# Graph layers on one core: the sums of gathered groups at block 9.8m+10 of a stretch, the last one in the next stretch, in place of block 9.5m+5

## The chip, the cores and the metric

The kernel runs on one core of one Trainium2 chip. The metric is device microseconds (us) of one execution, and a kernel's time is the median of its runs. One execution of the kernel before was recorded by the hardware profiler; all rows below come from that one.

## The reference, cut to what matters

There are 12,500 nodes with 64 features and 200,000 edges, each from node `src` to node `dst`, sorted by `dst`. A first network runs a small MLP over every edge in both directions and normalises the result. Then come two layers of the same form, and the change is in these alone:

```python
def _sage_layer(x, src, dst, deg_inv, Wl, bl, Wr):
    agg = jax.ops.segment_sum(x[src], dst, num_segments=n) * deg_inv
    h = agg @ Wl.T + bl + x @ Wr.T
    norm = jnp.maximum(jnp.linalg.norm(h, axis=-1, keepdims=True), EPS)
    return jax.nn.relu(h / norm)
h = _sage_layer(x, src, dst, deg_inv, Wl0, bl0, Wr0)
h = _sage_layer(h, src, dst, deg_inv, Wl1, bl1, Wr1)
```

What costs time in a layer is `segment_sum(x[src], dst)`: for each edge the row of its source is added to the sum of its destination.

## The kernel before, in words

The edges are cut into groups of 512 (`GROUP`), four tiles of 128. A layer sums these groups in two ways side by side. Most groups (240, in 16 stretches of 15) go the dense way: for a stretch of 15 groups, whose destinations lie within 512 nodes, and for each of the 98 blocks of 128 source nodes, TensorE (PE) multiplies 0/1 matrices. `rows_of(t)` (line 1522) picks the block's rows by source with `at_src`, ScalarE (ACT) casts the result to bf16 (line 1503), and `apply(t)` (lines 1536 and 1538) adds them at their destinations with `at_dst` into two accumulating banks. A step t is one block of one stretch, 16 x 98 steps in a layer; the bank sets alternate from stretch to stretch.

The other 10 groups of a stretch (`POOLG` = 10, m = 0 to 9) go the gathered way: GpSimd (POOL) issues four indirect DMAs per group (line 1390), each fetching 128 rows from DRAM into the group's own slot of `gb`. VectorE (DVE) makes the group's 0/1 matrix `oneh` (`compare`, line 1439), PE multiplies the two in eight short matmuls (`sums`, line 1548) into one of two alternating banks, and DVE adds the 64x64 result to `acc` (`add_sums`, through `add_window`, line 1446).

The order on each engine is written out by hand and is fixed. On PE, after `apply` of step t, `sums(i, m)` follows where t is block TAKE[m] of stretch i. It waits for the group's matrix, for the bank's previous addition, and for the landing of the four gathers. On DVE, block b issues, in this order: the comparison for a group where b is TAKE[m] - 5; every 7 blocks the source matrices (`sources`, line 1421); the destination matrix of 8 blocks ahead (`destinations(t + LEAD)`, line 1428), which waits until PE has applied the one 14 steps older; at block 4 the three wide additions of the stretch before (`add_dense`, line 1446, 64x512, the third after ACT copied the middle piece, line 1499); and at TAKE[m] + 2 the addition of group m, which waits for PE's sum. On POOL each gather waits for a count of destination matrices made: gather q of group m for block (4m + q) x 98/40 - 4 of its stretch, never below its first, plus one. It also waits until its buffer's last sum, a stretch ago, is done. SyncE loads lane numbers (`laneb`).

After the last stretch come three things: the last wide additions, a loop for groups that did not fit their window, and a stage that turns the sums into the next node rows.

Of the kernel before, what the change touches and what calls it, by code (L numbers as in the profile page):

```python
# [37 lines left out]
BLOCKS = -(-N // P)  # L38
NP = BLOCKS * P
SBG = 15  # L40
SBS = 16
# [3 lines left out]
POOLG = 10  # L45
# [32 lines left out]
def build(nc, x, src, dst, ea, W1f, b1f, W2f, b2f, W1p, b1p, W2p, b2p, Wc1, bc1, Wc2, bc2,  # L78
# [11 lines left out]
    with ctx:  # L90
# [1204 lines left out]

        ONE_SLOT = [0, 1, 2, 3] * 2 + [0, 1]
        SUM_SLOT = [0, 1] * 5
        TAKE = [19 * m // 2 + 5 for m in range(POOLG)]

        def before(slots_, m):  # L1300

            same = [k for k in range(POOLG) if slots_[k] == slots_[m]]
            at = same.index(m)
            return same[at - 1] - (POOLG if at == 0 else 0)
# [3 lines left out]
        for layer in range(2):  # L1308
# [45 lines left out]
            def psG(slot):  # L1354
                return bank[6 + slot][0:D, 0:W]
# [7 lines left out]
            with nc.Block() as block:  # L1363
# [31 lines left out]
                def _(dve):  # L1395
                    def indices(i):
                        dve.tensor_copy(nidx[:, i % 2, :, :], src_i[:, POOLG * i + PEG:POOLG * i + PEG + POOLG, :]).then_inc(t_nidx, 1)
# [19 lines left out]
                    def sources(k):  # L1417
                        dve.wait_ge(t_ln[k % 3], 16 * (k // 3 + 1))
                        if k >= 2:
                            dve.wait_ge(t_A, RING * (k - 1))  # L1420
                        dve.tensor_scalar(at_src[:, k % 2, :, :], laneb[:, k % 3, :, :], lane1[:, 0:1], None,  # L1421
                                          ALU.is_equal).then_inc(t_src, 1)

                    def destinations(t):
                        if t >= DR:
                            dve.wait_ge(t_ap, t - DR + 1)
                        b = t % BLOCKS
                        dve.tensor_scalar(at_dst[:, t % DR, :], iota16[:, :], metaf[:, b:b + 1], None,  # L1428
                                          ALU.is_equal).then_inc(t_at, 1)

                    def places_of(i):
                        if i >= 1:
                            dve.wait_ge(t_at, BLOCKS * i)
                        dve.tensor_copy(metaf[:, :], meta[:, i, 1, :]).then_inc(t_metaf, 1)
                        dve.wait_ge(t_metaf, i + 1)

                    def compare(i, m):
                        dve.wait_ge(t_S, POOLG * i + (before(ONE_SLOT, m) + 1 + POOLG))
                        dve.tensor_tensor(oneh[:, ONE_SLOT[m], :, :], window_b,
                                          rel[:, POOLG * i + PEG + m, :].unsqueeze(2).to_broadcast([P, TILES, W]),  # L1440
                                          ALU.is_equal).then_inc(t_one, 1)

                    def add_window(at, ps_v, width, i, n):
                        dve.wait_ge(t_acc, ADDS * i + (n + ADDS))
                        v = acc[0:D, bass.DynSlice(at, width)]
                        dve.tensor_tensor(v, v, ps_v, ALU.add).then_inc(t_acc, 1)

                    def add_sums(i, m):
                        at = dve.value_load(base_i[0:1, POOLG * i + PEG + m:POOLG * i + PEG + m + 1], min_val=0, max_val=N)
                        dve.wait_ge(t_S, POOLG * i + (m + 1 + POOLG))  # L1450
                        add_window(at, psG(SUM_SLOT[m]), W, i, m)

                    def add_dense(i):
                        at = dve.value_load(base_i[0:1, SBG * i:SBG * i + 1], min_val=0, max_val=N)
                        dve.wait_ge(t_ap, BLOCKS * i + BLOCKS)
                        add_window(at, psL[i % 2][0:D, :], SPAN, i, POOLG)
                        add_window(at, psHM[i % 2][0:D, :], SPAN, i, POOLG + 1)
                        dve.wait_ge(t_ms, i + 2)
                        add_window(at, midsum[:, :], SPAN, i, POOLG + 2)
# [5 lines left out]
                    for i in range(SBS):  # L1465
                        for b in range(BLOCKS):
                            t = BLOCKS * i + b
                            for m in range(POOLG):
                                if b == TAKE[m] - 5:
                                    compare(i, m)  # L1470
                            if t % RING == 0 and t // RING + 1 < CHUNKED:
                                sources(t // RING + 1)
                            if b + LEAD == BLOCKS and i + 1 < SBS:
                                places_of(i + 1)
                            if t + LEAD < STEPS:
                                destinations(t + LEAD)
                            if b == MID and i >= 1:
                                add_dense(i - 1)
                            for m in range(POOLG):
                                if b == TAKE[m] + 2:  # L1480
                                    add_sums(i, m)
                            if b == INDEXED and i < SBS - 1:
                                indices(i + 1)
                    add_dense(SBS - 1)

                @block.scalar
# [22 lines left out]
                @block.tensor  # L1509
                def _(pe):  # L1510
                    pe.sem_inc(t_S, POOLG)

                    def rows_of(t):
                        b = t % BLOCKS
                        j = t // 2
                        if t % RING == 0:
                            pe.wait_ge(t_src, t // RING + 1)
                        if t < BLOCKS and b % XB == 0:
                            pe.wait_ge(t_x, b // XB + 1)
                        if t % 2 == 0 and j >= AR:  # L1520
                            pe.wait_ge(t_cp, j - AR + 1)
                        pe.matmul(psA[j % AR][:, (t % 2) * PW:(t % 2 + 1) * PW], at_src[:, (t // RING) % 2, t % RING, :],  # L1522
                                  pieces[:, b, :], start=True, stop=True).then_inc(t_A, 1)

                    def apply(t):
                        i, b = t // BLOCKS, t % BLOCKS
                        j = t // 2
                        if t % 2 == 0:
                            pe.wait_ge(t_cp, j + 1)
                        if t == 0:  # L1530
                            pe.wait_ge(t_pad, 1)
                        pe.wait_ge(t_at, t + 1)
                        if b == 0 and i >= 2:
                            pe.wait_ge(t_acc, ADDS * (i - 1) + ADDS - 1)
                            pe.wait_ge(t_ms, i)
                        pe.matmul(psHM[i % 2][:, :], rows16[:, j % AR, t % 2, 0:2 * D], at_dst[:, t % DR, :],  # L1536
                                  start=(b == 0), stop=(b == BLOCKS - 1))
                        pe.matmul(psL[i % 2][:, :], rows16[:, j % AR, t % 2, 2 * D:4 * D], at_dst[:, t % DR, :],  # L1538
                                  start=(b == 0), stop=(b == BLOCKS - 1)).then_inc(t_ap, 1)

                    def sums(i, m):
                        pe.wait_ge(t_one, POOLG * i + (m + 1))
                        k = before(SUM_SLOT, m)
                        pe.wait_ge(t_acc, ADDS * i + ((k + 1 + ADDS) if k >= 0 else (k + POOLG + 1)))
                        pe.wait_ge(t_gat[m], 64 * i + 64)
                        pe.sem_inc(t_open2, 1)
                        for q in range(TILES):
                            last = pe.matmul(psG(SUM_SLOT[m]), gb1[:, m, q, :], oneh[:, ONE_SLOT[m], q, :],
                                             start=(q == 0), stop=(q == TILES - 1))
                        last.then_inc(t_S, 1)  # L1550

                    for j in range(STEPS // 2 + 1):
                        if j < STEPS // 2:
                            rows_of(2 * j)
                            rows_of(2 * j + 1)
                        if j >= 1:
                            for t in (2 * j - 2, 2 * j - 1):
                                apply(t)
                                for m in range(POOLG):
                                    if t % BLOCKS == TAKE[m]:  # L1560
                                        sums(t // BLOCKS, m)
            clear(edge_sems)

            with nc.Fori(0, passes) as r:
# [271 lines left out]
```

## Time and profile before

| | us |
|---|---|
| median of 3 runs | 7807.69 (7802.81 to 7816.76) |
| the profiled execution | 7803.06 |
| its span, first to last instruction | 7801.2 |
| PE busy in it | 6822.2 (87%) |
| POOL busy in it | 5814.2 (75%) |
| DVE busy in it | 4517.2 (58%) |
| first layer's pass over the groups | about 5479 to 6483 |
| second layer's pass | about 6613 to 7630 |

An engine is counted as busy while an instruction runs on it; waits, branches and the issue of plain DMAs are not. An indirect DMA does occupy POOL, since that engine writes its descriptors. Matmuls overlap, so a busy PE says that work was in it. "Idle before" is the time for which the engine stood before the instruction of the row, and the name behind the arrow is what ended it. "issue" means that nothing the profile shows was waited for.

### The profile page before, as it was taken

Reading aid. Unit: us, or ns where it says so; the run is one execution under the profiler, and the core shown is the slowest. Engines: PE = TensorE matmul, PEld = TensorE weight load, DVE = VectorE, ACT = ScalarE, POOL = GpSimd, SP = SyncE. Lnnn points to the kernel's source line nnn. Section 1 sums busy time; section 2 is a strip of 40 time slices with the busy share of each in tenths; the row PEclk is TensorE's granted clock in tenths of the full one; section 3 lists DMA queues with packets and bytes.
Section 4 is the critical chain, followed back from the end, with each engine's and each line's share of the span. In section 5 each row is a group of like instructions: output and inputs, shape, how many; then the busy total and the mean of one; then the engine's idle time right before and its main releaser. Section 6 shows DMA issues by size and latency. Waiting matters only on the chain. (4 is left out here: it accounts for less than half of the span.)

```text
span 7801.2 us, 143006 instructions
## 1 busy us (share of the span) xinstructions
PE 6822.2 (87%) x40496; PEld 5320.5 (68%) x40496; DVE 4517.2 (58%) x17274; ACT 2235.7 (29%) x4908; POOL 5814.2 (75%) x4690
## 2 busy tenths in 40 slices
PE   5998889899898999998988888988899996999993
PEld 4777778787777778877877777766445554554552
DVE  5777777777777777533333333333666664666663
ACT  2222222222222222222222222224334334333333
POOL 5888888888888888888888888852677774777773
PEclk7777777767777766767677766666999996999995
DMA  4333333333333333222222222222323234232242
GB/s 130 34 34 34 34 34 34 34 34 34 34 34 33 34 34 34 31 27 28 27 27 27 27 27 27 27 58 82 78 72 77 73 74 70 74 74 72 74 72 52
DMA packets 716773, 374.08 MB, mean 48 GB/s; under 512 B 550947, under 2 KB 666947, under 8 KB 716209
## 3 DMA queue, kind: packets, MB, share of 16 engines
q0 software_dynamic: 319648, 158.18, 20.1%
q1 hardware_dynamic: 394399, 210.89, 10.7%
q8 instruction: 123, 2.02, 0.1%
q10 hardware_dynamic: 2482, 2.00, 0.1%
q14 instruction: 121, 0.99, 0.0%
HBM read 289.60 MB, written 81.09 MB: 48 GB/s over the span
## 5 line engine op out<-in xcount | busy, mean ns | idle before, releaser
L666 POOL DMA_INDIRECT future<-sbuf,sidx x1564 | 2496.7, 1596 | 485.3 <-issue 456.2
L652 POOL DMA_INDIRECT gbuf<-in_x_dram,gidx x1564 | 1605.4, 1026 | 484.2 <-issue 471.5
L1536 PE MATMUL bank<-at_dst,rows 128*128 128x512 bf16 x3136 | 1197.5, 382 | 0.5 <-ACT rows L1503 0.5
L1538 PE MATMUL bank<-at_dst,rows 128*128 128x512 bf16 x3136 | 1195.9, 381 | 0.0
L1503 ACT CAST rows<-bank 128x384 bf16<-128x384 f32 x1568 | 751.1, 479 | 1250.1 <-PE bank L1522 1249.4
L1390 POOL DMA_INDIRECT gb<-x,nidx x640 | 734.1, 1147 | 320.9 <-issue 161.0
L1390 POOL DMA_INDIRECT gb<-h,nidx x640 | 753.0, 1177 | 293.7 <-issue 159.4
L1428 DVE TENSOR_SCALAR at_dst<-iota,metaf 128x512 bf16<-128x512 f16 x3136 | 954.1, 355 | 2.8 <-PE bank L1538 1.1
L978 PEld LDWEIGHTS bank<-w1pe,featT 96*128 96x128 f32 x3128 | 726.7, 270 | 308.0 <-issue 307.5
L979 PE MATMUL bank<-w1px,srcT 65*128 65x128 f32 x3128 | 819.7, 356 | 0.0
L978 PE MATMUL bank<-w1pe,featT 96*128 96x128 f32 x3128 | 819.7, 356 | 0.0
L961 PE MATMUL bank<-ident,gbuf 128*64 128x128 f32 x1564 | 297.8, 324 | 475.0 <-DMA gbuf<-in_x_dram,gidx 474.3
L979 PEld LDWEIGHTS bank<-w1px,srcT 65*128 65x128 f32 x3128 | 684.9, 270 | 0.0
L971 PE MATMUL bank<-featT,wwin 97*128 97x512 f32 x782 | 626.8, 895 | 0.0
L919 PE MATMUL bank<-msg,equal 128*128 128x64 f32 x3128 | 614.6, 360 | 0.0
L1522 PE MATMUL bank<-wide,at_src 128*128 128x192 bf16 x3136 | 520.2, 248 | 69.8 <-DVE at_src L1421 69.8
L1522 PEld LDWEIGHTS bank<-wide,at_src 128*128 128x128 bf16 x3136 | 295.3, 98 | 417.0 <-DVE at_src L1421 70.7
L919 PEld LDWEIGHTS bank<-msg,equal 128*128 128x128 f32 x3128 | 549.9, 264 | 36.5
L961 PEld LDWEIGHTS bank<-ident,gbuf 128*64 128x64 f32 x1564 | 163.4, 126 | 567.3 <-issue 558.0
L885 PE MATMUL bank<-comb,hid 128*128 128x64 f32 x3128 | 549.8, 335 | 0.0
L885 PEld LDWEIGHTS bank<-comb,hid 128*128 128x128 f32 x3128 | 516.7, 250 | 2.6
L831 DVE TENSOR_TENSOR hid<-hid,bank 128x512 f32<-128x512 f32 x391 | 266.4, 681 | 433.4 <-ACT hid L866 433.0
(260 smaller groups left out, 11259.8 us busy)
## 6 DMA issues: line engine op xcount, KB each, us to landing
laneb<-lanes SPq DMA_DIRECT2D x448, 224.0 KB
gbuf<-in_x_dram,gidx POOLq DMA_INDIRECT x1564
comb<-in_edge_attr_dram SPq DMA_DIRECT2D x391, 64.0 KB
future<-sbuf,sidx POOLq DMA_INDIRECT x1564, 3.2
blkb<-blkrow SPq DMA_DIRECT2D x240, 98.0 KB
future<-zero POOLq DMA_DIRECT2D x16, 800.0 KB, 18.0
fut<-future SPq DMA_DIRECT2D x100, 125.0 KB
gb<-x,nidx POOLq DMA_INDIRECT x644, 2.9
```

The source lines that it names most:

```text
L652: pool.indirect_dma_start(out=gbuf[:, b, q, :], out_offset=None, in_=x[:, :], in_offset=bass.IndirectOffsetOnAxis(ap=gidx[:, b, q:q + 1], ...
L666: pool.indirect_dma_start(out=future[q][:, :], out_offset=bass.IndirectOffsetOnAxis(ap=sidx[:, b, q:q + 1], axis=0), in_=sbuf[:, b, q, :], ...
L885: pe.matmul(psS[:, 0:W], hidp[:, b, q * P:(q + 1) * P], comb[:, b, q, 0:W], start=(q == 0), stop=(q == TILES - 1))
L919: last = pe.matmul(psD[:, q * D:(q + 1) * D], equal[:, b, q, :], msg[:, b, q, :], start=True, stop=True)
L978: pe.matmul(psP[:, tile], featT[0:W + DE, b, tile], w1pe[:, :], start=True, stop=False)
L979: last = pe.matmul(psP[:, tile], srcT[:, b, tile], w1px[:, :], start=False, stop=True)
L1390: pool.indirect_dma_start(out=gb1[:, m, q, :], out_offset=None, in_=frm[:, :], in_offset=bass.IndirectOffsetOnAxis(ap=nidx[:, i % 2, m, q: ...
L1428: dve.tensor_scalar(at_dst[:, t % DR, :], iota16[:, :], metaf[:, b:b + 1], None, ALU.is_equal).then_inc(t_at, 1)
L1503: act.copy(rows16[:, j % AR, :, 0:PW], psA[j % AR][:, 0:2 * PW].rearrange("p (h k) -> p h k", h=2)).then_inc(t_cp, 1)
L1522: pe.matmul(psA[j % AR][:, (t % 2) * PW:(t % 2 + 1) * PW], at_src[:, (t // RING) % 2, t % RING, :], pieces[:, b, :], start=True, stop=True ...
L1536: pe.matmul(psHM[i % 2][:, :], rows16[:, j % AR, t % 2, 0:2 * D], at_dst[:, t % DR, :], start=(b == 0), stop=(b == BLOCKS - 1))
L1538: pe.matmul(psL[i % 2][:, :], rows16[:, j % AR, t % 2, 2 * D:4 * D], at_dst[:, t % DR, :], start=(b == 0), stop=(b == BLOCKS - 1)).then_in ...
```

## The change

The places of the ten sums move from 5, 14, 24, 33, 43, 52, 62, 71, 81, 90 to 10, 19, 29, 39, 49, 59, 68, 78, 88, 98. The comparison stays five blocks ahead of the sum and the addition two behind it. Since the tenth sum (98) and its addition (100) now lie beyond the stretch's 98 blocks, they are taken at block 0 and block 2 of the next stretch; those of the last stretch stand behind the loop. `turn(t, due, m)` gives the stretch whose group m is due at step t, or none. The gates of the gathers are as they were.

```diff
-        TAKE = [19 * m // 2 + 5 for m in range(POOLG)]
+        TAKE = [49 * m // 5 + 10 for m in range(POOLG)]
+        ADDED = [at + 2 for at in TAKE]
+
+        def turn(t, due, m):
+
+            i = (t - due[m]) // BLOCKS
+            return i if i >= 0 and t == BLOCKS * i + due[m] else None
...
                             for m in range(POOLG):
-                                if b == TAKE[m] + 2:
-                                    add_sums(i, m)
+                                if turn(t, ADDED, m) is not None:
+                                    add_sums(turn(t, ADDED, m), m)
                             if b == INDEXED and i < SBS - 1:
                                 indices(i + 1)
+                    for m in range(POOLG):
+                        if ADDED[m] >= BLOCKS:
+                            add_sums(SBS - 1, m)
                     add_dense(SBS - 1)
...
                                 for m in range(POOLG):
-                                    if t % BLOCKS == TAKE[m]:
-                                        sums(t // BLOCKS, m)
+                                    if turn(t, TAKE, m) is not None:
+                                        sums(turn(t, TAKE, m), m)
+                    for m in range(POOLG):
+                        if TAKE[m] >= BLOCKS:
+                            sums(SBS - 1, m)
```

## Rows read from the trace of the kernel before

**Rows 1.** The page: busy us of each engine, share of the span, instructions.
```profile
PE 6822.2 (87%) x40496; PEld 5320.5 (68%) x40496; DVE 4517.2 (58%) x17274; ACT 2235.7 (29%) x4908; POOL 5814.2 (75%) x4690
```

**Rows 2.** Waits, 5544.9:6409.1 and 6678.8:7556.5: who <- whom: us, times, longest.
```profile
POOL gb L1390 <- issue: 130.8, 393, 1.3
POOL gb L1390 <- DVE at_dst L1428: 86.6, 163, 2.9
PE bank L1548 <- DMA gb<-x,nidx: 51.8, 48, 2.2
...
POOL gb L1390 <- issue: 129.2, 399, 1.5
POOL gb L1390 <- DVE at_dst L1428: 82.0, 159, 3.3
PE bank L1548 <- DMA gb<-h,nidx: 68.8, 67, 2.2
```

**Rows 3.** Busy us of all engines in three stretches, clock, DMA share, GB/s.
```profile
5544.90:5602.40 57.50, 57.50 (x375) 31.83 (x374) 41.15 (x138) 24.03 (x50) 40.92 (x40) 1.00 0.34 80
5663.50:5728.80 65.30, 57.88 (x377) 31.85 (x375) 40.83 (x138) 24.08 (x51) 51.53 (x40) 1.00 0.28 70
6036.20:6093.80 57.60, 57.60 (x376) 31.87 (x375) 41.44 (x139) 24.10 (x51) 40.68 (x40) 1.00 0.32 80
```

The engines in these rows are PE, PEld, DVE, ACT and POOL, in this order.

**Rows 4.** Groups by line (busy, mean ns, idle): gathers, 5544.9:5602.4, then 5663.5:5728.8.
```profile
L1390 POOL DMA_INDIRECT gb<-x,nidx x40 | 41.5, 1039 | 16.7 <-DVE at_dst L1428 8.4 <-issue 8.1 <-PE bank L1548 0.3
...
L1390 POOL DMA_INDIRECT gb<-x,nidx x40 | 51.8, 1295 | 14.0 <-issue 9.1 <-DVE at_dst L1428 4.9
```

**Rows 5.** Timeline, two bursts of DVE: start, us, engine line op, idle before.
```profile
5513.49 1.73 DVE L1428 TENSOR_SCALAR at_dst<-iota,metaf 128x512 bf16<-128x512 f16 x6
5514.61 0.95 POOL L1390 DMA_INDIRECT gb<-x,nidx  x1 [0.55 <-DVE at_dst L1428]
...
5523.15 0.21 DVE L1446 TENSOR_TENSOR acc<-acc,bank 64x64 f32 x1 [1.20 <-PE bank L1548]
...
5524.07 2.47 POOL L1390 DMA_INDIRECT gb<-x,nidx  x1 [0.30 <-issue]
...
5525.30 1.13 DVE L1428 TENSOR_SCALAR at_dst<-iota,metaf 128x512 bf16<-128x512 f16 x4
...
5528.76 0.65 PE L1548 MATMUL bank<-oneh,gb 128*64 128x64 f32 x8 [1.10 <-DMA gb<-x,nidx]
```

**Rows 6.** POOL's gathers alone in both middles: busy us (count), clock, DMA.
```profile
5544.90:6409.10 864.20, 646.03 (x559) 1.00 0.31 75
6678.80:7556.50 877.70, 665.61 (x561) 1.00 0.30 73
```

**Rows 7.** Waits in 5470:5544, 6605:6678, 6409:6483 and 7556:7630.
```profile
PE bank L1548 <- DMA gb<-x,nidx: 5.5, 4, 3.6
...
PE bank L1548 <- DMA gb<-h,nidx: 4.2, 2, 2.9
...
PE bank L1548 <- DMA gb<-x,nidx: 12.1, 7, 2.8
...
PE bank L1548 <- DMA gb<-h,nidx: 10.2, 5, 3.2
```

**Rows 8.** The gathers' queue (packets, MB, share), 5544.9:5602.4, then 6409:6483.
```profile
q0 software_dynamic: 1248, 1.28, 14.0%
...
q0 software_dynamic: 1216, 1.25, 65.5%
```

**Rows 9.** Timeline of PE and DVE at the end of layer 0's pass.
```profile
6476.54 0.68 PE L1548 MATMUL bank<-oneh,gb 128*64 128x64 f32 x8
...
6477.36 0.21 DVE L1446 TENSOR_TENSOR acc<-acc,bank 64x64 f32 x1 [2.94 <-PE bank L1548]
6480.81 1.40 DVE L1446 TENSOR_TENSOR acc<-acc,bank 64x512 f32 x2 [3.24 <-PE bank L1538]
6482.31 0.69 DVE L1446 TENSOR_TENSOR acc<-acc,midsum 64x512 f32 x1
```

## The prediction

> **What bounds the kernel now.** I read the page first. PE is busy 87% of the span and POOL 75%; no other engine is near [rows 1]. The change touches only the two layer passes, so the rest of the reading is there: from about 5479 to 6483 us and from 6613 to 7630 us. Each pass is 16 stretches of 98 blocks; the first and last stretch of each are taken apart from the 14 in the middle (5544.9 to 6409.1 and 6678.8 to 7556.5, 864.2 and 877.7 us, so 1741.9 us for 28 stretches, 62.21 us each).
>
> Second view, the waits of those middles: PE waits for nothing but the landings of gathers, 51.8 us in 48 places and 68.8 us in 67, never more than 2.2 us at once [rows 2]. So without them PE needs 864.2 - 51.8 = 812.4 and 877.7 - 68.8 = 808.9 us. That this floor is real is seen in stretches that have no such wait: 5544.9 to 5602.4 is 57.50 us long with PE busy 57.50, and 6036.2 to 6093.8 the same; one with waits takes 65.30 us with PE busy 57.88 [rows 3]. PE does the same work in all; the columns that differ are the length and POOL's: 40.92 and 40.68 against 51.53 us for 40 gathers [rows 3]. One gather occupies POOL for 1039 ns on average in the first kind and 1295 ns in the other [rows 4]; over the middles it is 646.03/559 = 1156 and 665.61/561 = 1186 ns [rows 6]. POOL's long gathers are therefore what sends PE into a wait.
>
> Why some are long is in the timeline of one of them: the gather that starts at 5524.07, while DVE works back to back from 5523.15 until 5526.43, takes 2.47 us, beside 0.95 for one that is not held. Its sum at 5528.76 then makes PE wait 1.10 us [rows 5]. The burst is DVE's catching up after it stood at the addition of a sum until PE had made it (1.20 us of idle before the 5523.15 row).
> The Trainium skill states this on the page "SBUF — State Buffer", section "Who interferes with whom": DVE's two-port modes, which a tensor_scalar can enter, and a GpSimd operation exclude each other, and the later one blocks fully. The 2.47 us agree; the gather that starts at 5514.61, in the midst of comparisons from 5513.49 to 5515.22, takes 0.95 [rows 5], so the trace is more lenient than the page.
>
> **The change, part by part.**
> *The sums on PE.* The places go from 5, 14, 24, 33, 43, 52, 62, 71, 81, 90 to 10, 19, 29, 39, 49, 59, 68, 78, 88, 98: later by 5 blocks at first and by 8 at last, 6.2 on average. A block costs 57.5/98 = 0.587 us, so the sum is 2.9 to 4.7 us later against its gathers, whose own gates (a count of destination matrices) are untouched. The longest wait in the middles is 2.2 us, so each wait as it stands is covered: at most 51.8 + 68.8 = 120.6 us go. No PE instruction is added.
>
> *What is late next: POOL.* It must still issue 40 gathers a stretch with 0.305 us between them, since the smallest idle time shown is 0.30 [rows 5]. With its durations unchanged, POOL needs 646.03 + 559 x 0.305 = 816.5 us in the first middle and 665.61 + 561 x 0.305 = 836.7 in the second [rows 6]. Its idle rows say the same: 130.8 + 86.6 and 129.2 + 82.0 us [rows 2], of which only 47 and 40 exceed that spacing. So if PE follows POOL, the middles give 47.7 + 41.0 = 88.7 us instead of 120.6. The duration is the unknown. From below it is 1039 ns, where POOL is not the limit (40 x 1.344 = 53.8 us a stretch); from above 1295 ns, where every group meets a burst (40 x 1.60 = 64.0 us, longer than today's 62.2) [rows 4]. DVE's bursts stay one per sum, and their place against the gathers' gates, which drifted by 0.3 block a group (9.5 against 9.8), now stays nearly the same for all ten. Since the slack is some 3.6 us on top of what there was, a gather of 2.47 us no longer stops PE, and POOL, which lags then, catches up wherever a burst misses it. I take the middle between PE's floor and POOL's, 105 us.
>
> *The first stretch.* PE's DMA waits are 5.5 and 4.2 us [rows 7]. The largest, 3.6 us, stands before the first sum and is for gathers that cannot start earlier; five blocks are 2.9 us, which leaves 0.7 us of it, and nothing of layer 1's largest, 2.9. I take 8 of the 9.7 us, a little under 9.0 for what the next sums may meet.
>
> *The last stretch.* 12.1 and 10.2 us of wait [rows 7]. Here the gathers' queue takes 65.5% of all DMA engines against 14.0% in an ordinary stretch, with as many gathers [rows 8]. Transfers set the pace, so a later sum only moves the wait behind the last landing. What is gained is at the very end: now the last sum at 6476.54 is followed by 7 blocks of PE and then DVE's three wide additions to 6483.0 [rows 9], 6.5 us from that sum to the end. Moved behind the last block, the same sum is followed by 0.82 us to its addition, 0.21 us of it, and 2.2 us of wide additions, 3.2 us: 3.3 us less a layer if transfers, not PE, are last. With DVE held later, the gates open further ahead, so the transfers may be packed closer; 1 us for that. I take 9 us for both layers.
>
> *DVE at the border of stretches.* The tenth sum is now added at DVE's block 2, two blocks ahead of the wide additions at block 4, so they queue behind it. The wide additions take 2.2 us at the end of the pass [rows 9]; with a wait for ACT's copy between them (estimated at half a us), 2.7. When they begin, DVE has made matrices to block 12, and PE stands at block 1 or 2: ten blocks, 5.9 us of cover. Cost nothing; with that cover gone it would be at most 2.7 us of PE a border, 30 x 2.7 = 81 us. POOL's gate for sums of a stretch ago, the four comparison buffers and PE's two banks are all passed tens of blocks or two sums earlier, as now; no DMA or queue is moved past another.
>
> *Sum.* 105 + 8 + 9 = 122 us off the profiled execution's 7803.06 (span 7801.2 and 1.9 around it): 7681. The median of before is 4.6 us above that execution, so the median forecast is 7686.
>
> **The rivals.**
> *A. PE's floor.* POOL's gathers become as short as in the two undisturbed stretches, and all 120.6 go: 120.6 + 17 = 138, 7670 on the median; with every wait of both ends gone too, 152.6, 7655. For it: in those stretches POOL even has 8.4 us of idle for gates [rows 4]. Against: that is 2 stretches of 28.
> *B. POOL is the bound at today's durations, or worse.* 88.7 + 17 = 106: 7702. If an always busy POOL meets more bursts (its extra 1156 - 955 ns grows by a tenth or two, 20 to 40 ns on 1120 gathers), 22 to 45 us are lost again: up to 7747. For it: layer 1's POOL need is 28 us over PE's.
> *C. The other side: a fixed phase that is the bad one.* With 9.8 in both rhythms, a gather could begin inside the burst in every group, as in the 65.30 us stretch. POOL then needs over 64 us a stretch, the added slack is used up within a stretch or two (1.5 to 2 us lost in each), and from there PE waits for landings again, each released late. 28 x 65.3 = 1828.4 against 1741.9: 86.5 us more, 17 less at the ends: 7877. It decides where a gather averages over (62.2/40 - 0.305) = 1250 ns. Against: a lagging POOL changes its phase, and the middles' means, 1156 and 1186, are well under 1250.
> [...]
> *D. No change.* Later sums meet the same waits after one slack's worth: 3.6 us a layer, 7800. It needs POOL at 62 us a stretch by itself; its need is 58.3 and 59.8.
> *E. The clock.* A stretch without waits could bring a lower granted clock. Both had 1.00 with PE busy for all of it [rows 3]; a share of C's chance at most.
>
> **Chances.** Forecast (7665 to 7700) 0.47, A's part below that 0.10, B 0.27, D 0.05, C and E 0.11. A difference under 0.2% can't be told from none here. Faster 0.84, within it 0.05, slower 0.11. The likeliest case's own range is 7665 to 7705; 8 in 10 are between 7655 and 7760.
>
> **What would show it.** PE's DMA waits at the sums' line: under 30 us over both layers instead of 152.6, most of it in the last stretches; middle stretches of 57.6 to 59 us; POOL's waits for the destination matrices shrinking from 86.6 and 82.0 if POOL became the bound, staying if PE did; the last sum right before the three wide additions. A mean gather above 1250 ns, or waits of PE at most sums, would prove me wrong; so would PE waiting for DVE's matrices after a border.

## The result and the profile after

The changed kernel takes 7777.78 us (median of 7 runs, 7760.61 to 7796.89) against 7807.69 (median of 7, 7794.25 to 7817.09). The ratio is 0.9964, with a 95% interval of 0.995 to 0.9979: faster by some 30 us, where 122 were forecast, and outside the stated range of 7655 to 7760. The profiled execution took 7782.76 us with a span of 7780.6.

The waits of the two middles (the 14 stretches between the first and the last of a layer, now 5538.4 to 6400.1 and 6669.2 to 7534.8): who waited for whom, us in total, times, longest us.

```profile
DVE acc L1452 <- PE bank L1557: 252.8, 124, 4.0
POOL gb L1396 <- issue: 123.4, 405, 0.3
...
PE bank L1557 <- DMA gb<-x,nidx: 48.7, 50, 3.1
POOL gb L1396 <- DVE at_dst L1434: 48.3, 154, 1.6
...
DVE acc L1452 <- PE bank L1557: 258.3, 126, 4.6
POOL gb L1396 <- issue: 123.7, 406, 0.3
...
POOL gb L1396 <- DVE at_dst L1434: 49.7, 154, 2.3
PE bank L1557 <- DMA gb<-h,nidx: 47.2, 37, 3.3
```

PE still waits 48.7 and 47.2 us for landings, against 51.8 and 68.8 before [rows 2]. POOL's idle time is now 123.4 + 48.3 = 171.7 and 173.4 us, down from 217 and 211: no more than the 0.305 us between any two of its 559 and 560 gathers (170.5 and 170.8). So POOL never stands idle in the middles beyond that spacing. The same stretches with POOL's gathers alone (length, busy us and count, granted clock, DMA share, GB/s):

```profile
5538.40:6400.10 861.70, 690.03 (x559) 0.99 0.31 75
6669.20:7534.80 865.60, 692.26 (x560) 0.99 0.31 74
```

559 gathers occupy it for 690.03 us, against 646.03 before [rows 6]: 1234 ns each, not 1156. In layer 1 it is 1236, not 1186. 690.03 + 559 x 0.305 = 860.5 us is the middle's length of 861.7. POOL is the bound, at longer gathers than before. The middles lost 1741.9 - 1727.3 = 14.6 us.

PE's waits for landings fell by more than that, by 120.6 - 95.9 = 24.7 us. The middles with all engines, before and then after, show where the rest went:

```profile
5544.90:6409.10 864.20, 811.17 (x5237) 447.07 (x5236) 572.61 (x1919) 336.83 (x700) 646.03 (x559) 1.00 0.31 75
6678.80:7556.50 877.70, 808.41 (x5237) 445.95 (x5236) 571.22 (x1918) 336.83 (x700) 665.61 (x561) 1.00 0.30 73
```

```profile
5538.40:6400.10 861.70, 812.53 (x5237) 447.56 (x5236) 568.32 (x1918) 336.87 (x700) 690.03 (x559) 0.99 0.31 75
6669.20:7534.80 865.60, 817.83 (x5237) 450.32 (x5235) 568.90 (x1918) 336.87 (x700) 692.26 (x560) 0.99 0.31 74
```

PE's busy time for the same matmuls rose by 10.8 us (1619.6 to 1630.4), and the granted clock is 0.99 in place of 1.00. Part of what were waits is thus busy time now. Since POOL's time is the middle's length, this isn't shown to have cost anything.

Three stretches of layer 0, all engines (PE, PEld, DVE, ACT, POOL), to lay beside [rows 3]:

```profile
5538.40:5601.00 62.60, 57.66 (x376) 31.78 (x375) 40.13 (x137) 24.07 (x50) 50.75 (x39) 1.00 0.30 73
5601.10:5661.40 60.30, 57.62 (x376) 31.81 (x374) 41.17 (x137) 24.06 (x50) 47.81 (x42) 1.00 0.31 77
5661.40:5720.70 59.30, 57.65 (x377) 31.85 (x375) 40.51 (x137) 24.06 (x50) 47.41 (x40) 1.00 0.31 77
```

PE's and DVE's columns are nearly those of before. None of the three is a stretch of 57.5 us with POOL at 41, or one of 65 with 51.5. Over all 14 of this middle, the mean gather of a stretch's 40 now lies between 1.17 and 1.31 us, where it lay between 1.01 and 1.28.

The end of layer 0's pass, the timeline of PE and then of DVE (start us, us):

```profile
6469.72 0.38 PE L1547 MATMUL bank<-at_dst,rows 128*128 128x512 bf16 x1
6470.44 0.65 PE L1557 MATMUL bank<-oneh,gb 128*64 128x64 f32 x8 [0.34 <-DMA gb<-x,nidx]
...
6471.23 0.21 DVE L1452 TENSOR_TENSOR acc<-acc,bank 64x64 f32 x1 [4.93 <-PE bank L1557]
6472.05 1.39 DVE L1452 TENSOR_TENSOR acc<-acc,bank 64x512 f32 x2 [0.61 <-DVE acc L1452]
6473.54 0.68 DVE L1452 TENSOR_TENSOR acc<-acc,midsum 64x512 f32 x1
```

The last sum stands where the change puts it. From it to the end are 3.8 us, against 6.5 [rows 9]. Before it PE waits 0.34 us for its gathers to land.

### The profile page after: what moved, and what is told of

Read it like the earlier page. It is cut to its first block and busy times, and to the rows that moved or that the text cites. A ratio compares the mean times of both kernels' runs of the same rounds, so it can differ in the third digit from the quotient of the medians.

```text
span 7780.6 us, 143006 instructions
## 1 busy us (share of the span) xinstructions
PE 6823.7 (88%) x40496; PEld 5317.8 (68%) x40496; DVE 4508.9 (58%) x17274; ACT 2236.1 (29%) x4908; POOL 5902.6 (76%) x4690
## 5 line engine op out<-in xcount | busy, mean ns | idle before, releaser
L1396 POOL DMA_INDIRECT gb<-x,nidx x640 | 787.2, 1230 | 263.1 <-issue 140.5
L1396 POOL DMA_INDIRECT gb<-h,nidx x640 | 791.0, 1236 | 244.1 <-issue 142.6
```

Source lines behind the costliest of these rows:

```text
L1396: pool.indirect_dma_start(out=gb1[:, m, q, :], out_offset=None, in_=frm[:, :], in_offset=bass.IndirectOffsetOnAxis(ap=nidx[:, i % 2, m, q: ...
```

## The experiments

Each edit is against the changed kernel unless said otherwise. The medians of the kernel before beside the three sets were 7804.88, 7811.77 and 7803.49 us. The theory: DVE is held at an addition, which means that it stands there until PE has made the sum. Afterwards it catches up in a burst of comparisons; POOL's gathers that meet the burst are lengthened, and POOL is the bound.

**DVE not held at all.**

```diff
-        ADDED = [at + 2 for at in TAKE]
+        ADDED = [at + 7 for at in TAKE]
...
-MID = 4
+MID = 8
```

> The changed kernel with one more edit: DVE's addition of a sum stands 7 blocks behind the sum in place of 2 (and the wide additions at block 8 in place of 4), so that DVE, at most 6 blocks ahead, is never held by it and has no burst to catch up. Theory 1 (POOL is the bound because DVE's burst after each hold lengthens the gathers): the mean gather falls from 1236 ns to 1050 or less, POOL shows idle for the destination matrices again, middle stretches go from about 61.7 us to 58 to 59, and the time to 7670 to 7700. Theory 2 (the gathers are long whenever POOL never idles, whatever the shape of DVE's work, since DVE is as busy): the mean gather stays at 1200 or more and the time at 7770 to 7790. Theory 3 (transfers land late, not POOL's issue): the mean gather falls but PE's waits for landings stay near 100 us and the time near 7770.

Measured: 7645.98 us (7641.56 to 7656.55), ratio 0.98 (0.9781 to 0.9819). That is 2% under the kernel before, and under the 7670 to 7700 of the burst theory. Its two middles, all engines:

```profile
5536.90:6342.40 805.50, 805.50 (x5239) 445.90 (x5237) 592.44 (x1919) 336.92 (x700) 597.67 (x561) 1.00 0.34 80
6603.30:7408.80 805.50, 805.50 (x5239) 445.90 (x5237) 591.81 (x1919) 336.91 (x700) 598.51 (x562) 1.00 0.34 80
```

PE is busy for every one of 805.50 us in both, 57.5 us a stretch, and POOL's gathers take 597.67/561 = 1065 ns. DVE runs the same number of instructions (1919) as in the kernel before, and is busy for more of the time, 592.4 us in layer 0 against 568.3 in the changed kernel. Theory 2 (long gathers whenever DVE is as busy) and theory 3 (late transfers) both fall.

**How long the hold is.** Three more places of the same idea. With the addition 4 behind the sum (`ADDED = at + 4`, `MID = 6`):

> The changed kernel with the addition 4 blocks behind the sum (wide additions at block 6). DVE is then held about two blocks less at every sum and has two matrices less to catch up. If the hold and its burst set the gathers' length, this lies between the changed kernel (mean gather 1236 ns, 7778 us) and the one with 7 blocks (1067 ns, 7646): 1130 to 1190 ns, 7680 to 7750. If only a complete end of the hold counts, it stays at 7770 to 7790.

With the addition at the sum's own block (`ADDED = at`, `MID = 4`):

> The changed kernel with the addition at the sum's own block: DVE is held two blocks longer and catches up two matrices more. Burst theory: mean gather 1270 to 1330 ns, middle stretches of 63 to 65 us, 7810 to 7870. If a sum's hold has nothing to do with it and what counted in the run with 7 blocks was only that POOL's gates open earlier: the same 7770 to 7790, or faster.

With the addition 2 behind, but matrices made further ahead (`LEAD = 11` for 8):

> The changed kernel with DVE making destination matrices 11 blocks ahead of its own block in place of 8; the addition stays 2 blocks behind the sum, and the matrices' 14 buffers stay. At an addition DVE has then made all the matrices that the buffers allow, so it is held but has nothing to catch up afterwards. Burst theory: as with the addition at 4 or 7, mean gather 1050 to 1080 ns, middle stretches 57.5 us, 7640 to 7665. Rival (what helped at 4 and 7 was that the addition itself, with its access to the sums, moved away from something): 7765 to 7790.

Measured: 7645.73 us (ratio 0.9786, 0.9769 to 0.9802), 7996.43 (1.0246, 1.0223 to 1.027) and 7647.34 (0.9793, 0.9764 to 0.9822). The groups by line in one window, 5600 to 6300 us of layer 0, show both links of the theory: the gathers (busy us, mean ns, idle before) and DVE's additions with their idle time and what ended it.

Addition at the sum's own block:

```profile
L1396 POOL DMA_INDIRECT gb<-x,nidx x402 | 571.5, 1422 | 128.8 <-issue 99.4 <-DVE at_dst L1434 29.2 <-PE bank L1557 0.3
L1452 DVE TENSOR_TENSOR acc<-acc,bank 64x64 f32 (+1 forms) x121 | 35.1, 290 | 293.7 <-PE bank L1557 289.7 <-issue 3.2
```

The kernel before:

```profile
L1390 POOL DMA_INDIRECT gb<-x,nidx x453 | 526.6, 1162 | 175.0 <-issue 106.6 <-DVE at_dst L1428 67.8 <-PE bank L1548 0.6
L1446 DVE TENSOR_TENSOR acc<-acc,bank 64x64 f32 (+1 forms) x136 | 40.2, 295 | 211.0 <-PE bank L1548 206.6 <-PE bank L1538 2.5 <-issue 1.4
```

The changed kernel:

```profile
L1396 POOL DMA_INDIRECT gb<-x,nidx x457 | 560.0, 1225 | 140.6 <-issue 99.4 <-DVE at_dst L1434 41.3
L1452 DVE TENSOR_TENSOR acc<-acc,bank 64x64 f32 x138 | 40.5, 294 | 211.4 <-PE bank L1557 205.5 <-issue 4.4 <-PE bank L1547 1.0
```

Addition 4 behind:

```profile
L1396 POOL DMA_INDIRECT gb<-x,nidx x488 | 519.6, 1065 | 181.7 <-issue 100.6 <-DVE at_dst L1434 81.0
L1452 DVE TENSOR_TENSOR acc<-acc,bank 64x64 f32 (+1 forms) x146 | 42.2, 289 | 71.4 <-PE bank L1557 68.3 <-PE bank L1547 0.4
```

`LEAD = 11`:

```profile
L1396 POOL DMA_INDIRECT gb<-x,nidx x487 | 508.8, 1045 | 191.5 <-DVE at_dst L1434 115.7 <-issue 73.1 <-PE bank L1557 2.7
L1452 DVE TENSOR_TENSOR acc<-acc,bank 64x64 f32 (+1 forms) x146 | 42.3, 290 | 97.0 <-PE bank L1557 90.4 <-PE bank L1547 6.2
```

Addition 7 behind:

```profile
L1396 POOL DMA_INDIRECT gb<-x,nidx x485 | 518.7, 1069 | 182.4 <-DVE at_dst L1434 100.5 <-issue 81.9
L1452 DVE TENSOR_TENSOR acc<-acc,bank 64x64 f32 (+1 forms) x147 | 42.7, 290 | 25.3 <-issue 17.3 <-PE bank L1547 4.5
```

Among the changed kernel and its four variants, DVE's wait for PE's sums falls from 289.7 us (addition at the sum) to 205.5 (changed), 90.4 (`LEAD` 11), 68.3 (4 behind) and 0 (7 behind); the mean gather from 1422 to 1225, 1045, 1065 and 1069 ns. The kernel before doesn't fit that row: it has the changed kernel's wait, 206.6 us, and a mean of 1162. So the total hold isn't all that counts. At 90 us of hold or less the gathers are all near 1050 ns, under the 1132 that PE's pace asks for (worked out below), and nothing is left to win: three different edits end at 7646 to 7647. I expected the one with 4 halfway (7680 to 7750) and was wrong there. At the other end 7996 is far beyond the 7870 that I gave as the worst, and 1422 ns is beyond the 1270 to 1330 expected. LEAD 11 leaves each addition two blocks behind its sum and still 90.4 us of hold, but almost nothing to catch up, and its gathers are the shortest of these (8 of 1120 over 2 us, against 138 in the changed kernel). So neither the addition's own place nor the hold by itself is what counts.

The traces' single gathers say the same. Over both middles of the changed kernel (1120 gathers), 572 start while no comparison for `at_src` or `at_dst` runs on DVE, and average 1.02 us; 548 start during one, and average 1.46. Each of the 138 gathers over 2 us has such comparisons running for at least 74% of its time.

**The wide additions alone** (`MID = 8`, nothing else).

> The changed kernel with the wide additions at block 8 in place of 4 and nothing else, the second edit of the run with 7 blocks by itself. Theory: it takes no hold away, so 7765 to 7790 like the changed kernel. If it gives over 30 us, part of the 132 us of that run is the wide additions' place.

Measured: 7784.00 us, ratio 0.997 (0.9957 to 0.9983), as the changed kernel. The second edit of the first experiment brings nothing.

**The old places, DVE not held** (`TAKE = 19 * m // 2 + 5`, `ADDED = at + 7`, `MID = 4`).

> The kernel before with the addition 7 blocks behind the sum in place of 2, sums at 9.5m+5 as before. Theory 1: the mean gather falls from 1156 and 1186 ns to 1050 or less, and with it most of PE's 152.6 us of waits, though the sums stand as early as before: 7680 to 7720, so that the place of the sum is worth little once bursts are gone. Theory 2: no change, 7800 to 7815.

Measured: 7654.75 us, ratio 0.981 (0.9791 to 0.983), with PE's waits in the middles down to 1.1 us and 0.4. So the sums of the kernel before were not too early. With short gathers the median is 9 us above that of the changed places, but the two sets of runs overlap (7647.06 to 7673.87 and 7641.56 to 7656.55), so a worth of the places isn't shown.

**PE's floor** (one gather of four left out, three landings waited for).

> The changed kernel with the fourth gather of each group left out (PE multiplies the third one's rows twice, so part of the sums is not computed). It shows PE's floor. Theory 1: with 30 gathers a stretch POOL needs about 46 us plus its long gathers and is not the bound; middle stretches 57.7 us, or up to 58.5 where the granted clock falls for a moment; PE's waits under 10 us; 7640 to 7670. Theory 3 (transfers): waits remain over 30 us, 7700 or more. If the clock takes back what is won, PE's busy time grows: 7690 or more with no waits.

Measured: 7623.14 us, ratio 0.977 (0.9751 to 0.979), under the range that I gave. The middle and the last stretch of layer 0, all engines, and then the last stretch of the kernel with the addition at 7:

```profile
5528.80:6334.40 805.60, 805.60 (x5240) 446.02 (x5238) 565.54 (x1918) 336.91 (x700) 548.25 (x421) 1.00 0.30 74
6334.40:6393.10 58.70, 57.44 (x373) 31.48 (x371) 35.77 (x122) 23.59 (x49) 36.49 (x26) 1.00 0.67 55
```

```profile
6342.40:6408.40 66.00, 58.94 (x372) 32.11 (x369) 36.90 (x121) 23.58 (x49) 38.95 (x36) 0.97 0.84 53
```

The middle is 805.6 us here as with all four gathers and DVE unheld: 57.5 a stretch is PE's floor. The remaining 23 us between the two kernels are mostly the last stretches: in layer 0 it is 66.0 with four gathers and 58.7 with three, in layer 1 67.1 and 57.4. DVE is held here too (178.5 us between 5600 and 6300), and a gather takes 548.25/421 = 1302 ns; at 30 a stretch that costs nothing. POOL's idle time, 805.60 - 548.25 = 257 us, is twice what the spacing asks for (421 x 0.305 = 128), so gathers are long here although POOL does stand idle.

**The change's two parts.** The pace of 9.8 from the old first place (`49 * m // 5 + 5`):

> One part of the change alone: the pace of 9.8 blocks, but from block 5 (sums at 5, 14, 24, 34, 44, 54, 63, 73, 83, 93), so that no sum is later than before by more than 3 blocks and none crosses a border. If the fixed phase between bursts and gates is what lengthened the gathers (rival C of the prediction), the mean gather rises to 1230 as in the changed kernel, here with less slack: 7800 to 7840, slower than before. If it is POOL's never idling (the slack) that did it, the mean gather stays near 1150 to 1190 and the time is 7785 to 7805.

The old pace, five blocks later (`19 * m // 2 + 10`):

> The other part of the change alone: every sum five blocks later than before, at the old pace (9.5m+10: 10, 19, 29, 38, 48, 57, 67, 76, 86, 95), none in the next stretch. With the pace of 9.8 from block 5 the time rose to 7887. If lateness is what the change gained by, and the pace what it lost by, this one is well under the changed kernel: 7700 to 7750. If POOL without idle has gathers of 1236 ns at either pace: 7765 to 7795.

And the pace of 9.8 from block 8:

> The pace of 9.8 blocks from block 8, between 5 (7887 us, slower than before) and 10 (7778). If it is the slack that counts, 7800 to 7835. If the phase between bursts and the gathers' gates (one gate every 2.45 blocks) counts, this is half a period and more from both and leaves that line, to either side: under 7770 or over 7850.

Measured: 7887.26 us (ratio 1.0107, 1.0085 to 1.013), 7777.48 (0.9953, 0.9936 to 0.997) and 7761.50 (0.9944, 0.9925 to 0.9963). Five blocks of lateness alone bring all of the change's gain, and nothing beyond it: the 7700 to 7750 of a pace that costs did not come. From block 5 the pace alone costs some 80 us, more than either expectation allowed, although no sum is earlier than before and seven are later. POOL's gathers in the middle of layer 0 there:

```profile
5542.00:6468.00 926.00, 731.37 (x561) 0.98 0.28 70
```

731.37/561 = 1304 ns, over rival C's line of 1250, and here its consequence, a pass slower than before. From 8 it is 7761.50. That is no worse than the changed kernel (the intervals of the two ratios overlap), and a line by slack (7800 to 7835) misses it. So something beside the slack counts. It need not be the phase: taken in gate periods of 2.45 blocks, 8 lies only 0.2 of a period from 5 and from 10, not half a one as I expected, and 5 and 10 themselves have the same phase (5/2.45 = 2.04). Why the mean between 5600 and 6300 us is 1284 ns at 5 and 1218 at 8 isn't settled.

**A version on top** (`AHEAD = 20` for 4, with the addition at 7 and the wide ones at 8).

> The version with the addition 7 blocks behind, with gates of the gathers opened up to 16 blocks earlier (AHEAD 20 in place of 4). The middles are at PE's floor (57.5 us a stretch), so only the last stretch can gain, where transfers are last: they queue up sooner. 3 to 8 us a layer: 7630 to 7642. If gathers meet more bursts again, the middles leave 57.5 and it is slower than 7646.

Measured: 7641.29 us, ratio 0.9787 (0.9758 to 0.9816). PE's waits in layer 0's last stretch fall from 7.9 us to 5.3. It is the lowest median with the full computation, but its 7634.54 to 7650.05 overlap those of the version without it, so the 5 us are not shown.

## Why the prediction was wrong

- *PE's floor* is real and even lower: with DVE not held 805.5 us in each middle, in place of 812.4 and 808.9. As named under what is late next, the gathers stood in the way.
- *POOL as what is late next* was named, and its working was right in form: its time is 40 gathers at their duration plus 0.305. **The step that failed is the duration.** I bounded it by 1039 and 1295 ns and took "the middle between PE's floor and POOL's, 105 us", since "POOL, which lags then, catches up wherever a burst misses it". It rose to 1234 and 1236 ns: 44.0 + 26.6 = 70.6 us more than before over 1119 gathers. 88.7 - 70.6 leaves 18 us, and 14.6 were measured. Rival B had POOL as the bound at longer gathers, but sized the growth at 22 to 45 us. The sign that I had named for POOL as the bound came: its waits for destination matrices shrank from 86.6 and 82.0 to 48.3 and 49.7 us. PE's waits at the sums, which I wanted under 30 us, stayed at 124.5.
- *Why it rose* stays open. That bursts of comparisons are what lengthens gathers is shown by the runs on the hold. But the changed kernel has the same one hold a sum, 257.3 us of it before in the first middle and 252.8 after, and no more meetings: in both middles 626 gathers started during a comparison before and 548 after, and 177 and 183 took over 1.3 us. What rose is how long the met ones are held: 82 over 2 us before, 138 after. One explanation is that POOL without idle time has a gather on whenever a burst begins. It was not tried by itself, and the run with three gathers speaks against it, with 1302 ns on a POOL that stood idle. Rival B's more bursts met isn't borne out either.
- *The slack* was taken as one that absorbs long gathers. It does so only while the mean is under PE's pace, 57.5/40 - 0.305 = 1132 ns. Before already had 1156 and 1186. By that line, which I had all numbers for, later sums alone could not bring PE to its floor. The line I gave, 1250 ns, was where it gets slower than before.
- *The first stretch*: PE's DMA waits of 5.5 and 4.2 us [rows 7] became 2.4 and 4.1, so 3 us in place of 8. The *last stretch*: 12.1 and 10.2 became 9.4 and 12.7. What the end gained behind the last sum, 2.7 us, it lost ahead of it. From the last stretch's first block to the last addition are 73.9 us before (6409.1 to 6483.0) and 74.1 after (6400.1 to 6474.2) in layer 0, and 73.4 and 75.8 in layer 1 (7556.5 to 7629.9, 7534.8 to 7610.6): no gain, and some 2.6 us lost, in place of 9 gained.
- *The border*: no wait of PE for DVE appeared, and moving the wide additions changed nothing. Cost nothing, as forecast.
- *Rival C* fell for this change. Its time and its mean gather came one edit away, at 7887 us and, in layer 0, 1304 ns; that a fixed phase is the reason there isn't shown. *Rival D*: 7778 is under 7792, the lower edge of no change, but nearer to it than to my forecast.
- *Rival E*: the granted clock of the middles did go from 1.00 to 0.99, and PE's busy time up by 10.8 us, but with POOL as the bound that isn't shown to have cost time. It isn't the denser PE that did it: with PE busy for all 805.5 us the clock is 1.00, and in the run with the addition at the sum, where PE is busy for 605.75 of 700 us, it is 0.95.

The Trainium skill's page "SBUF — State Buffer", section "Who interferes with whom", says that issue order, not the operation's shape, decides who blocks. Here the same comparisons cost POOL a mean of 1422 or 1045 ns a gather by how they were bunched, so the runs agree that their shape isn't what decides; what the order of issue does by itself no run shows. I had used one unheld gather in a burst to call the trace more lenient. On the count that was right, since 303 of the 548 gathers started during a comparison take under 1.0 us. But it said nothing of the price, which is in the mean of a window.

## What to carry to other kernels

An engine that must wait in the middle of its order can cost twice: it stands, and then it bursts, and here POOL's gathers paid for the burst. Before moving a consumer later, compare the producer's mean time per item with the bound's pace: where it is above, slack is used up once and buys nothing afterwards. Here the right edit was not when PE takes the sums, but how far behind it DVE adds them, or how far ahead it works: 2%, against 0.4% for the change.

## What the hardware showed that was not expected

An indirect gather of 128 rows takes POOL 0.947 us at least and 0.952 in the median (changed kernel, both layers), and its mean between 5600 and 6300 us goes from 1045 to 1422 ns by how DVE's work is bunched. In this timeline of the changed kernel a gather that starts just ahead of a run of comparisons takes 2.19 us. The one before it starts at 5910.12, also with DVE at work, and takes 0.95:

```profile
5910.12 0.95 POOL L1396 DMA_INDIRECT gb<-x,nidx  x1 [0.30 <-DVE at_dst L1434]
5910.63 0.20 DVE L1452 TENSOR_TENSOR acc<-acc,bank 64x64 f32 x1
...
5911.38 2.19 POOL L1396 DMA_INDIRECT gb<-x,nidx  x1 [0.30 <-DVE at_dst L1434]
5911.43 0.44 DVE L1427 TENSOR_SCALAR at_src<-laneb,lane 128x896 bf16<-128x896 f16 x1
5911.79 1.39 DVE L1434 TENSOR_SCALAR at_dst<-iota,metaf 128x512 bf16<-128x512 f16 x5
```

In the last stretch of a pass about the same number of gathers keeps the DMA engines busy nearly 6 times as long: queue 0 takes 62.7% of 75 us there after the change and 65.5% of 74 before, against 14.0% of 57.5 in an ordinary stretch [rows 8]. With one gather of four left out, that stretch of layer 0 is 58.7 us long, against 66.0 in the kernel with four and the addition at 7. Why these gathers are slower wasn't tried.
